# A cross-attention and FFN kernel with a new order of work on every engine, the query weights first in their queue, and part of the last batch's FFN scaling on VectorE

## The edit

- The synchronising engine sends for the first context tile, then for the query weights in two transfers, then for the first x. ScalarE no longer sends for the query weights; its queue starts with positions and key/value weights.
- For the last batch, the second half of the FFN's hidden layer is scaled and biased on VectorE (`scale_last`) and no longer on ScalarE. The clip that follows is the same.
- Constant products are issued in the last two steps as well (`keep_busy_late`), and stand at other places in the first steps.
- Every engine's list has a new order, and the pieces are assigned to the banks anew. On VectorE the query weights are centred after the angle tables; on ScalarE both roundings of FFN weights are one step earlier; on VectorE the first clip of the rounded weights is one step earlier and the second stays.

```diff
@@ -39,9 +39,9 @@
 STEPS = BATCH + S_FFN + 1
 
 
-MX0, WO, VV, H1, SK1, MX1, YY, SQ0, SQ1, QK, SK0, AT1, XQ, H0, AT2 = range(15)
+H0, AT2, WO, VV, H1, MX1, SK1, SQ0, YY, QK, SQ1, SK0, AT1, XQ, MX0 = range(15)
 PIECES = 15
-PIECE_BANK = (1, 1, 2, 0, 1, 0, 2, 1, 0, 1, 2, 0, 1, 2, 0)
+PIECE_BANK = (2, 1, 0, 2, 1, 0, 0, 1, 2, 0, 1, 2, 1, 0, 0)
 UNITS = 4
 EXPO = 3
...
@@ -342,20 +343,23 @@
 
             def body(st):
                 late = Step(st.s - 1)
+                if late.has(S_MAX):
+                    place_maxima(late, 1, S_MAX)
                 if st.s == 1:
                     load_both(3)
-                if late.has(S_MAX):
-                    place_maxima(late, 0, S_MAX)
+                if late.has(S_FFN) and late.ring(S_FFN) == 1:
+                    store(late)
+                if st.has(S_MAX):
+                    place_maxima(st, 0, S_MAX)
                 if st.s == 3:
                     load_both(4)
-                if late.has(S_MAX):
-                    place_maxima(late, 1, S_MAX)
-                if late.has(S_FFN) and late.ring(S_FFN) == 1:
-                    store(late)
-
-            load_both(0)
+
+            load_parts(0)
+            for c in range(DC):
+                sp.dma_start(wq[:, c, :], wq_d[128 * c:128 * c + 128, :]).then_inc(wq_loaded, 16)
+            load(0)
             load_both(1)
-            sp.wait_ge(wq_loaded, 16)
+            sp.wait_ge(wq_loaded, 16 * DC)
             sp.wait_ge(wkv_loaded, 16)
             sp.dma_start(w1[:, :, :], w1_d.rearrange("(c p) f -> p c f", p=128)).then_inc(w_loaded, 16)
...
         @block.scalar
         def _(act):
-            act.dma_start(wq[:, :, :], wq_d.rearrange("(c p) d -> p c d", p=128)).then_inc(wq_loaded, 16)
             act.dma_start(pos_sb[:, :, :], pos.rearrange("b t p -> t b p")).then_inc(pos_loaded, 16)
             act.dma_start(wkv[:, :], wkv_d).then_inc(wkv_loaded, 16)
             act.wait_ge(id_ready, 4)
@@ -599,6 +600,8 @@
             def relu(st, half):
 
                 r = st.ring(S_FFN)
+                if half == 1 and st.batch(S_FFN) == BATCH - 1:
+                    return
                 st.wait(act, h_in_psum, S_FFN, 2, half + 1)
                 st.wait(act, hq_ready, S_FFN, 2, half - 3)
                 if st.s == S_FFN and half == 0:
...
@@ -623,44 +626,43 @@
 
             def body(st):
                 late = Step(st.s - 1)
-                if late.has(S_OUT):
-                    copy_av(late)
                 if st.s == 3:
                     split_wout()
+                if late.has(S_FFN):
+                    relu(late, 0)
+                if late.has(S_ATT):
+                    exponentials(late, 3)
+                if late.has(S_PROJ):
+                    split_high(late)
+                if late.has(S_FFN):
+                    relu(late, 1)
+                if late.has(S_PROJ):
+                    copy_v(late)
+                if st.has(S_ATT):
+                    exponentials(st, 0)
                 if late.has(S_STACK):
-                    copy_queries(late, 0)
-                if late.s == 2:
+                    copy_keys(late, 1)
+                if st.s == 2:
                     round_weights(0)
-                if late.has(S_STACK):
-                    copy_queries(late, 1)
-                if late.has(S_ATT):
-                    exponentials(late, 1)
-                if late.has(S_STACK):
-                    copy_keys(late, 0)
-                if late.has(S_FFN):
-                    copy_xqT(late)
-                if late.has(S_ATT):
-                    exponentials(late, 2)
+                if st.has(S_STACK):
+                    copy_queries(st, 0)
+                if st.has(S_OUT):
+                    copy_av(st)
+                if st.s == 2:
+                    round_weights(1)
+                if st.has(S_ATT):
+                    exponentials(st, 1)
+                if st.has(S_STACK):
+                    copy_queries(st, 1)
+                    copy_keys(st, 0)
...
@@ -862,10 +864,23 @@
                     st.wait(dve, xqT_in_psum, S_FFN, 1, -1)
                     dve.tensor_scalar(xq[:, r, :], xq_i[:, r, :], QMIN, QMAX, ALU.max, ALU.min).then_inc(xq_ready, 1)
 
+            def scale_last(st):
+
+                r = st.ring(S_FFN)
+                st.wait(dve, h_in_psum, S_FFN, 2, 2)
+                for c in range(4):
+                    f = 4 + c
+                    ins = dve.tensor_scalar(h_i[:, r, f, :], ps_misc[PIECE_BANK[H1]][:, 128 * c:128 * c + 128],
+                                            relu_scale[:, :], b1q[:, f:f + 1], ALU.mult, ALU.add)
+                ins.then_inc(last_scaled, 1)
+
             def clip_h(st, half):
                 r = st.ring(S_FFN)
                 fs = slice(4 * half, 4 * half + 4)
-                st.wait(dve, relu_done, S_FFN, 2, half + 1)
+                if half == 1 and st.batch(S_FFN) == BATCH - 1:
+                    dve.wait_ge(last_scaled, 1)
+                else:
+                    st.wait(dve, relu_done, S_FFN, 2, half + 1)
                 st.wait(dve, y_in_psum, S_FFN, 1, -1)
                 dve.tensor_scalar(hq[:, r, fs, :], h_i[:, r, fs, :], 0.0, HMAX, ALU.max, ALU.min).then_inc(hq_ready, 1)
...
             def body(st):
                 late = Step(st.s - 1)
-                if late.has(S_MAX):
-                    maxima(late, 1)
-                if late.has(S_PROJ):
-                    rope(late)
-                if st.has(S_PROJ):
-                    norm1_stats(st)
                 if late.has(S_OUT):
                     normalise(late)
+                if late.has(S_MAX):
+                    maxima(late, 2)
+                    copy_maxima(late, 0, S_MAX)
+                if st.s == 2:
+                    spread_maxima()
+                if st.s == 0:
+                    rope_tables()
+                if late.has(S_FFN) and late.batch(S_FFN) == BATCH - 1:
+                    scale_last(late)
                 if st.s == 0:
                     centre_wq()
                 if late.s == 2:
-                    quantise_weights(0)
-                if st.s == 0:
-                    rope_tables()
-                if st.s == 2:
-                    spread_maxima()
-                if late.has(S_MAX):
-                    maxima(late, 2)
-                    copy_maxima(late, 0, S_MAX)
-                if st.has(S_PROJ):
-                    norm1_moments(st)
+                    quantise_weights(1)
...
             def claim(st, piece):
 
@@ -982,14 +999,17 @@
                     prev = Step(now + (piece - back) // PIECES - behind.get(p, 0))
                     s_, stage, per, k = emptied[p]
                     if PIECE_BANK[p] == bank_n and prev.has(stage):
-                        prev.wait(pe, s_, stage, per, k)
+                        if p == H1 and prev.batch(stage) == BATCH - 1:
+                            pe.wait_ge(last_scaled, 1)
+                        else:
+                            prev.wait(pe, s_, stage, per, k)
                         break
                 return ps_misc[bank_n]
 
             def centre_sums():
 
                 pe.wait_ge(mean_ready, 1)
-                pe.wait_ge(wq_loaded, 16)
+                pe.wait_ge(wq_loaded, 16 * DC)
                 for c in range(DC):
                     ins = mm(ps_max[:, 0, 0:DIM], mean_of[:, :], wq[:, c, :], c == 0, c == DC - 1)
                 ins.then_inc(sums_in_psum, 1)
...
@@ -998,6 +1018,12 @@
 
                 pe.wait_ge(id_ready, 4)
                 pe.wait_ge(ident_bf_ready, 1)
+                for _ in range(n):
+                    mm(ps_av[:, 0:256], ident_bf[:, :], ident[:, :].bitcast(BF16))
+
+            def keep_busy_late(n):
+
+                pe.wait_ge(av_copied, BATCH)
                 for _ in range(n):
                     mm(ps_av[:, 0:256], ident_bf[:, :], ident[:, :].bitcast(BF16))
 
...
@@ -1181,80 +1207,99 @@
 
             def body(st):
                 late = Step(st.s - 1)
+                later = Step(st.s - 2)
+                if st.s == STEPS - 2:
+                    keep_busy_late(4)
+                if late.has(S_FFN):
+                    hidden(late, 0, H0)
                 if st.s == 1:
                     keep_busy(8)
-                if late.s == 0:
-                    keep_busy(8)
-                if late.has(S_MAX):
-                    transpose_maxima(late, 0, S_MAX, MX0)
...
+                    keep_busy(8)
+                if st.s == 2:
+                    spread_weight_maxima()
+                if st.s == STEPS - 1:
+                    keep_busy_late(4)
+                if late.has(S_ATT):
+                    weigh_values(late, 3)
+                if st.s == STEPS - 1:
+                    keep_busy_late(4)
+                if late.s == 0:
+                    keep_busy(8)
+                if late.has(S_STACK):
+                    transpose_rows(late, SK1, K_AT, k_in_psum, 1)
+                if st.s == 0:
+                    keep_busy(8)
```

(154 more changed lines are left out.)

33 lines of the change are left out of this document (5 added, 28 removed).

## The computation

```python
x = x + attention(layernorm(x), ctx_1024, pos, pos, Wq, Wkv, Wout, bout)   # x: 16 x 128 x 256, 32 heads of 8
    # q = x @ Wq; k, v = split(ctx @ Wkv); q, k = rope(q, pos), rope(k, pos)
    # softmax(q k^T / sqrt(8)) v, then @ Wout + bout
x = x + ffn(layernorm(x), W1, b1, W2, b2, s1, s2)
    # x_q = fake_quant(x, s1, -8, 7)            W_q = fake_quant(W, max|W| / 7, -8, 7)
    # h_q = fake_quant(relu(x_q @ W1_q^T + b1_q), s2, 0, 15)     1024 hidden columns
    # out = h_q @ W2_q^T + b2_q
```

## Where the time went without the edit

| what | before |
|---|---|
| median of 3 runs | 249.44 us (249.37 to 250.34) |
| the profiled execution | 249.89 us, its span 248.0 us |
| TensorE busy (weight loads) | 221.0 us, 89% (175.7 us) |
| VectorE busy | 196.6 us, 79% |
| ScalarE busy | 185.6 us, 75% |
| GpSimd busy | 140.5 us, 57% |
| TensorE's share of the chain that ended last | 71% |

### Its profile

How to read it: one execution, slowest core, us unless ns; L and a number is a source line. 1 busy time by engine, 2 the same in 40 slices (tenths; PEclk the granted TensorE clock), 3 DMA queues, 4 the chain that set the end, 5 groups by cost and what they waited for, 6 DMA issues and landing times.

```text
span 248.0 us, 8414 instructions
## 1 busy us (share of the span) xinstructions
PE 221.0 (89%) x3222; PEld 175.7 (71%) x3222; DVE 196.6 (79%) x418; ACT 185.6 (75%) x346; POOL 140.5 (57%) x232
## 2 busy tenths in 40 slices
PE   1649985888999999999999999999999999999753
PEld 1448873767688888888888888888787877677531
DVE  6869578858797979797989898989898887884641
ACT  1402468477779797979797979797979798888662
POOL 1678466494948484848484848484846470421220
PEclk9968998699999999999999999999999999999995
DMA  7596005700000001000100010001000100010101
GB/s 147 217 335 231 5 0 163 268 4 1 5 4 4 4 1 46 5 5 5 44 4 4 4 48 1 5 4 46 4 5 1 49 4 5 11 40 1 46 0 42
DMA packets 11382, 11.30 MB, mean 46 GB/s; under 512 B 3920, under 2 KB 10576, under 8 KB 11216
## 3 DMA queue, kind: packets, MB, share of 16 engines
q1 hardware_dynamic: 8864, 10.23, 12.6%
q10 hardware_dynamic: 2480, 0.54, 1.1%
HBM read 8.41 MB, written 2.10 MB: 42 GB/s over the span
## 4 chain that ended last, share of the span: by engine, by line
PE 71%; POOL 7%; issue 7%; DVE 6%; ACT 5%; DMA 2%; ACTq 1%; POOLq 0%; DVEq 0%
PE ps_misc L951 43%; PE ps_av L951 13%; PE ps_exp L951 12%; PE ps_max L951 3%; DVE mx L801 3%; ACT h_i L608 2%; DMA wkv<-in_L_xattn_Wkv_dram 2%; POOL rot L446 2%; POOL xcT_hi L433 1%; ACT qk_rows L552 1%; POOL v_strip L397 1%; ACT w_i L618 1%; POOL xcT_lo L436 1%; DVE by_cos L791 1%; POOL qk_rows L457 1%
## 5 line engine op out<-in xcount | busy, mean ns | idle before, releaser
L801 DVE TENSOR_REDUCE mx<-ps_max 128x8 f32<-128x1024 f32 x64 | 77.9, 1218 | 10.6 <-PE ps_max L951 10.5
L578 ACT ACTIVATE expo<-ps_exp 128x1024 f32<-128x1024 f32 x64 | 67.3, 1052 | 7.7 <-PE ps_exp L951 7.5
L446 POOL TENSOR_TENSOR rot<-by_cos,by_sin 128x256 f32<-128x256 f32 x32 | 23.1, 743 | 54.0 <-DVE by_sin L791 54.0
L608 ACT ACTIVATE h_i<-ps_misc,b1q,relu_scale 128x128 int16<-128x128 f32 x128 | 48.8, 486 | 1.0 <-PE ps_misc L951 1.0
L951 PE MATMUL ps_exp<-q_stack,k_stack 25*128 25x128 f32 x512 | 42.9, 284 | 4.6 <-DVE mx L801 2.4
L951 PEld LDWEIGHTS ps_exp<-q_stack,k_stack 25*128 25x128 f32 x512 | 34.4, 187 | 16.5 <-DVE mx L801 8.5
L951 PE MATMUL ps_misc<-ident,qk_rows 128*128 128x128 f32 x256 | 41.6, 287 | 1.8 <-POOL qk_rows L457 0.8
L951 PE MATMUL ps_av<-expo,v_strip 128*32 128x128 f32 x1024 | 41.0, 279 | 0.0
L951 PEld LDWEIGHTS ps_misc<-ident,qk_rows 128*128 128x128 f32 x256 | 28.3, 143 | 7.2 <-issue 2.8
L951 PEld LDWEIGHTS ps_av<-expo,v_strip 128*32 128x32 f32 x1024 | 24.1, 109 | 9.1 <-issue 5.9
L565 ACT CAST q_stack<-ps_misc 128x512 fp32r<-128x512 f32 x32 | 19.8, 623 | 13.1 <-PE ps_misc L951 13.1
(11 more groups left out here) (119 smaller groups left out, 455.4 us busy)
## 6 DMA issues: line engine op xcount, KB each, us to landing
w<-in_L_ffn_W_dram SPq DMA_DIRECT2D x2, 1024.0 KB, 6.3
out_dram<-y SPq DMA_DIRECT2D x8, 256.0 KB, 2.1
xcT<-in_ctx_dram SPq DMA_DIRECT2D x1, 1536.0 KB, 7.7
x_all<-in_x_dram SPq DMA_DIRECT2D x1, 1024.0 KB, 10.1
xcT<-in_ctx_dram SPq DMA_DIRECT2D x1, 768.0 KB, 7.2
x_all<-in_x_dram SPq DMA_DIRECT2D x1, 512.0 KB, 8.1
q_stack<-mxT SPq DMA_DIRECT2D x32, 8.0 KB
xcT<-in_ctx_dram SPq DMA_DIRECT2D x2, 192.0 KB, 4.2
```

The costliest lines, as they stand in the source:

```text
L446: pool.tensor_tensor(out[:, :, c, :], kept[:, :, c, :], turned[:, :, 1 - c, :], ALU.add).then_inc(rot_ready, 1)
L578: act.activation(expo[:, at, :], ps_exp[:, :, :].rearrange("p m t -> p (m t)"), ACT.Exp, scale=SCALE)\
L608: ins = act.activation(h_i[:, r, f, :], ps_misc[PIECE_BANK[(H0, H1)[half]]][:, 128 * c:128 * c + 128], ACT.Relu, bias=b1q[:, f:f + 1], sca ...
L801: dve.tensor_reduce(out=mx[:, r, 8 * unit:8 * unit + 8], in_=ps_max[:, :, :].rearrange("p m (i k) -> p (m i) k", i=4), axis=AX.X, op=ALU.m ...
```

## Forecast, written ahead of the run

The prediction took TensorE to set the pace between the two ends, busy 19.97 of 20.00 us. Its sum was 249.4 - 1.3 (end) - 2.2 (filling) = 245.9 us, range 242.3 to 249.0 us.

## Timing with the edit

Faster: a run takes 2.7% less time than it did.

| what | before | after |
|---|---|---|
| median, 13 executions each | 250.33 us (249.0 to 250.5) | 246.93 us (242.63 to 249.0) |
| ratio after to before, 95% interval | | 0.9725 (0.9695 to 0.9754) |
| the profiled execution, its span | 249.89 us, 248.0 us | 242.63 us, 240.8 us |

The profiled execution is one of the three; between the medians the gain is 3.40 us.

What follows compares the result with a forecast made beforehand.

Steps and rivals of the forecast that it cites:

- the filling of the pipeline: Start of the kernel, clock 0.63 and 0.69 from 40 to 50 us: 2.2 us of 3.4 us withheld should return.
- The query weights' transfer: Kernel start: key weights' transfer goes out about half a microsecond earlier, later centring delays the sine; together counted as zero.
- The clock that no longer falls: From 40 to 50 us: 2.2 us returned of the 3.4 us that the low clock withheld.
- The reason that was given: From 40 to 50 us: rounding one step earlier and denser constant products should return 2.2 us of clock loss.
- One step earlier: Early steps: rounding of FFN weights moved one step ahead, credited jointly with denser constant products for 2.2 us.
- The middle: Between the two ends: TensorE sets the pace, no matrix work moved or removed; counted as nothing, any price a new wait.
- The end: Last batch's chain of scaling, clips and projection: output step begins 1.0 to 1.6 us earlier, taken as 1.3 us.
- The strongest way to slower: TensorE waits 0.25 us in each of about 14 full steps, 3.5 us, start returns nothing: 251.6 us; slower 0.13.

## Looking back

### Why the prediction was right in the total and wrong in its parts

The forecast was 245.9 us in a range of 242.3 to 249.0 us; measured were 246.93 us as a median and a ratio of 0.9725, or 243.4 us. Direction and range held, the total in part by luck: terms that were put at nothing paid, and the clock gave back less than was counted on. The parts are read from the profiled executions, 7.16 us apart at the last output. The one after the change is among the three shortest of thirteen, which took 242.63 to 243.84 us; the other ten took 246.39 to 249.0 us.

**The main cause, in the profiled execution, is the filling of the pipeline, and there the earlier start of the first batch.** The first output came at 76.40 us in place of 80.98, 4.58 of the 7.16 us. Of these, 3.58 us were there when the first batch's maxima were sent, at 35.00 us in place of 38.58, with the clock at 1.00 from 22 us up to there in both. The half clock before 22 us is worth little there: in an execution with the last loads sent earlier, at 1.00 from 10 us on, they went out at 34.84 us. The forecast gave the filling 2.2 us, all of it for the clock.

- *The query weights' transfer was counted as zero.* This step was wrong. It reasoned that the key and value weights go out half a microsecond earlier but that the sine, later, takes it back. The sine ran at 10.52 us in place of 13.01, earlier and not later. With the new queue order alone the kernel before took 0.9948 (0.9917 to 0.9978) of its time, 1.3 us off 249.96 us; the first batch's maxima went out 1.18 us earlier and the first output came at 79.54 us, 1.44 us earlier.
- *The new order of work in the first 35 us was not counted at all.* It holds the other 2.40 of the 3.58 us, the new places of the constant products included. With only these products put back, the changed kernel sent the maxima 0.64 us later; with only these moved, the kernel before sent them 0.89 us earlier. With the rounding of the FFN weights back in its old place they went out at 34.84 us, no later, so the rounding is not it. That leaves 1.5 to 1.8 us for the other lists, an estimate by subtraction; no run tells one list from another.
- *The clock that no longer falls* was forecast at 2.2 us. In the profiled execution of the changed kernel it stays at 1.00 from 40 to 50 us, where it was 0.63 and 0.69 before. With the last loads moved forward the changed kernel ran once at half clock from about 39 to 46 us, and from its first exponentials to its sixth took 14.65 us in place of 12.85 us: 1.80 us for one fall. The size was about right, but from the maxima to the first output only 1.00 us was left, 41.40 in place of 42.40 us, because a stall of 1.90 us came in (below). The reason that was given did not hold. Constant products placed as in the new order but in the old order of work left the kernel at 0.9974 (0.9932 to 1.0016), with the clock at half from 46 to 54 us. With the rounding in its old place the first exponentials began at 39.32 us against 39.31. "One step earlier" was itself misread: the new lists are turned, so step 2 there is partly step 3 of the old ones. Nor does the clock stay up as a rule: the changed kernel's mean granted clock was 0.986 in the profiled execution and 0.952 to 0.972 in ten of thirteen.

Between the medians, 250.33 and 246.93 us, the gain is 3.40 us. From the first output to the last every trace of the old order takes 163.95 or 163.96 us, and every trace of the new one with VectorE's half 161.38 to 161.51 us, whether the clock fell before or not. So middle and end give about 2.5 us of the 3.40 and the filling some 0.9 us: an estimate, since none of the ten longer executions was traced.

**The middle was counted as zero and gave 1.38 us** from the first output to the fifteenth. It belongs to the new order: that stretch takes 158.09 to 158.11 us in three traces of the old order and 156.73 to 156.88 us in five of the new, whatever else they change. The forecast took TensorE's busy time, 19.97 of 20.00 us, as a bound. The time from output to output fell all the same, from 12.34 to 12.20 us on average over the first nine intervals, while weight loads that waited for the maxima went from 20 waits and 4.2 us to 10 waits and 2.4 us between 80 and 200 us. That these waits are the cause was argued from the trace and not tested; other waits of the weight loads grew, and their whole idle time fell from 23.0 to 21.1 us. The Trainium skill ("Trainium Kernel Development and Optimization", Best Practices) warns that busy time of matmuls is a poor measure of the distance to the limit, and names the busy share of weight loads as one of two better ones; here the weight loads' 16.05 of 20 us left room that the 19.97 hid.

**The end was forecast at 1.3 us and gave 1.20 us**, from 5.85 to 4.65 us between the last two outputs. With the second half of the last batch back on ScalarE and the late constant products kept it was 5.35 us: 0.70 us belong to VectorE's half. The other 0.50 us go with the clock, the last four products taking 0.61 us at 1.00 in place of 1.05 us in a stretch at 0.76; no run left out the constant products alone. One thing was otherwise than forecast: VectorE clips both halves behind its scalings, so eight products and not four were left at the end, 1.03 us.

**The strongest way to slower, a new wait of TensorE in each full step, did not come; another one did, once.** The maxima's 8 KB stand in the queue behind 2.5 MB of inputs for later batches, and TensorE idles for 1.90 us before 56.95 us. Sending for these inputs one step earlier, at the head of step 2, removed the wait. The half clock that followed it in two variants did not come then either (0.50 from 64 to 66 us with the rounding in its old place, and with the constant products in theirs; 1.00 from 64 to 66 us without the wait). Four executions then lay between 242.57 and 243.95 us, although the last half was back on ScalarE, and four with more constant products in step 3 between 242.94 and 244.99 us, against ten of thirteen over 246 us with the loads in their later place. The Trainium skill ("DMA: Bandwidth & Descriptors", Queues, rings and completion order) says that on each DMA engine the descriptors of one ring are consumed in order; the wait that went away with the place in the queue agrees.

What stays open is what lets the clock fall between 39 and 48 us in some kernels and not in the profiled execution of the changed one, what makes ten of its thirteen executions longer, and how much of the filling each list brings.

### What to carry to other kernels

A small transfer that an engine waits for should not follow megabytes in the same queue: send for the bulk where nothing small comes behind it. An engine that is busy for all of a stretch by its records may still wait in it, so look at the waits of its weight loads before calling the stretch its limit. Price a fall of the clock by the same stretch of work at either level, and test what causes it before building on it. Before crediting the clock, compare when an early piece of work is done, at a time when the clock is the same in both traces, and compare the profiled execution with all the others.

### What the runs showed of the hardware

The clock went to half, 1.2 GHz, after TensorE had been idle: with the constant products put back it was busy for 0.24 of 2 us from 58 to 60 us, behind a wait of 1.95 us, and the clock was at 0.50 from 62 us. It also fell after TensorE had been busy for 2.00 of 2 us from 36 to 40 us and for 1.21 of 2 us from 44 to 46 us, while the profiled execution of the changed kernel kept 1.00 with 4.12 and 4.09 us busy of 5, and through an idle time of 1.90 us before 56.95 us. Filling the idle time of 36 to 40 us did not prevent the fall; it came after 46 us in place of 39 us. The Trainium skill ("TensorE: Matmul & The Clock Gate", Part 1) ties the lower level to an idle TensorE; the first of these falls agrees, the second does not show it.

The order in which two weight transfers are sent for at the very start was worth more than their issue time. With the query weights in the other queue the issue of the key and value weights began 0.52 us earlier (1.23 in place of 1.75 us), GpSimd began to split these weights 1.02 us earlier (7.66 in place of 8.68 us), and the first projection started 1.06 us earlier (14.47 in place of 15.53 us).
